# Window attention: projections and values interleaved with the scores, output products put directly behind one another

## The chip, the cores and the metric

The kernel runs on one core of one Trainium2 chip. The metric is device time in microseconds (us) of one execution; lower is better. Engines: PE (TensorE, matrix products and transposes), DVE (VectorE), ACT (ScalarE), POOL (GpSimd) and SP (SyncE, which here only issues DMAs). Each engine runs its own instruction list strictly in the order written; they meet only at semaphores.

## The reference

The program is a two-layer gated decoder on x of 16 batches x 128 channels x 1024. Only the first block matters here, cut to its core:

```python
x = x + tanh(g_xattn[0]) * L0_xattn(layernorm(x), ctx, Wq, bq, Wk, bk, Wv, bv, Wo, bo)

def L0_xattn(x, cond, ...):              # B=16, C=128, T=1024, 8 heads of 16, window 16
    q = Wq @ x + bq;  k = Wk @ cond + bk;  v = Wv @ cond + bv
    k_win, v_win = windows of 16 positions around each t, zero padded
    dots = einsum('bhdt,bhdtw->bhtw', q, k_win) * hd**-0.5
    attn = softmax(dots, axis=-1)
    out  = einsum('bhtw,bhdtw->bhdt', attn, v_win)
    return Wo @ out + bo
```

Behind it follow a feed-forward block with fake quantization, a second attention over the same context, and a SwiGLU feed-forward block with low-rank additions. They take most of the time and the change doesn't touch them.

## The kernel before

`gated_decoder` calls one function for each stage, and a stage begins when the one ahead has ended. `window_attention` (L54 to L480) is the first. It treats one batch after the other; a batch is a 128x1024 tile. Its loop runs b from -2 to 15 on every engine, and one turn of the loop (a "round" below) works on several batches at once: it projects batch b+2, takes scores and softmax of batch b+1, and attends and writes batch b. DVE also normalizes x of batch b+3 (`stats`, `norm`).

Of one batch, in order: `project(n, 1, a)` makes half a of the keys and `project(n, 0, a)` of the queries (one 128x512 product each), which ACT moves from the single PSUM bank `prj` to SBUF with the bias (`key`, `query`). `values(n, a)` makes half of the values in the same bank, and DVE moves them to `vt` (`value`). Since all six products of a batch share `prj`, each waits until the one ahead has been moved out. SP copies the keys by 8 DMAs into `kbd`, one block for each head (`spread_keys`), stores `vt` to DRAM (`store_values`) and reads it back by 8 DMAs into `vbd` (`spread_values`), which needs the store to have landed.

`scores(n, t)`, t from 0 to 7, multiplies 128 positions of q with `kbd` into one of three PSUM banks `sps`; ACT copies the middle third to `sc` (`middle`), DVE puts the two other thirds in by two predicated copies (`select`). When all eight are in, DVE takes the largest (`largest`, L337), subtracts it (`shift`, L341), ACT takes the exponential (L277), and DVE sums and inverts (`sums`). PE transposes the weights (`turn`), DVE masks them (`mask_p`), and PE multiplies with `vbd` in eight steps (`attend`, 12 small products each) into `pvp`. DVE divides `pvp` by the sums (`normalize`, L353, tile `on`), PE transposes `on` (`output`, L445), ACT copies the result to `o` (L274), PE multiplies with Wo (`final`, L451), and DVE adds bias and x (`result`, L359).

The order of the work is the order in which each engine's block is written. On PE a round is: `turn(b)`; two keys projections between three scores; `attend` and the other scores in alternation; the two queries projections; the transposes of `output(b)`; the two `values`; `final(b)`. So the queries projections stand between the last `attend` and the transposes of `on`, and the values between these transposes and `final`. Each `scores(n, 0)` waits until all 8 key DMAs of batch n have landed (semaphore `kb`). DVE has one row of order: mask, eight selects, largest, normalize, shift, stats, value 0, sums, value 1, norm, result. SP has: store y, load x, load cond, spread keys, store values, spread values.

Of the kernel before, what the change touches and what calls it, by code (L numbers as in the profile page):

```python
# [53 lines left out]
def window_attention(nc, x_in, ctx_in, gates, wq, wk, wv, wo, bq, bk, bv, bo, x_out):  # L54
# [11 lines left out]
    with ExitStack() as ctx:  # L66
# [54 lines left out]
        def there(n):  # L121
            return 0 <= n < B

        @block.sync
        def _(sp):
# [53 lines left out]
            for b in range(-2, B):  # L179
                if b >= 1:  # L180
                    store(b - 1)
                    if there(b + 3):
                        load_x(b + 3)
                if b >= -1 and there(b + 3):
                    load_cond(b + 3)
                if there(b + 2):
                    spread_keys(b + 2)
                    store_values(b + 2)
                    spread_values(b + 2)
            store(B - 1)  # L190
            sp.wait_ge(S["out"], 16 * B)
# [42 lines left out]
        @block.scalar  # L234
        def _(act):
            act.wait_ge(S["consts"], 16 * 10)
            act.activation(g[:, 1:2], g[:, 0:1], ACT.Tanh).then_inc(S["gate"], 1)
            act.wait_ge(S["gate"], 1)

            act.activation(w4[:, 3, :], w4[:, 3, :], ACT.Identity, scale=g[:, 1:2]).then_inc(S["gate"], 1)  # L240
            act.activation(bias[:, 3:4], bias[:, 3:4], ACT.Identity, scale=g[:, 1:2]).then_inc(S["gate"], 1)
            act.wait_ge(S["c1"], 5)

            def query(n, a):
                act.wait_ge(S["pq"], 2 * n + a + 1)
                past(act, "s", NK * (n - 1))
                act.activation(q[n % 2][:, 512 * a:512 * a + 512], prj[:, :], ACT.Identity, bias=bias[:, 0:1]).then_inc(S["sbq"], 1)

            def key(n, a):
                act.wait_ge(S["pk"], 2 * n + a + 1)  # L250
                past(act, "kb", 16 * H * n)
                act.activation(kp[:, PAD + 512 * a:PAD + 512 * a + 512], prj[:, :], ACT.Identity, bias=bias[:, 1:2]).then_inc(S["sbk"], 1)

            def middle(n, t):
                i = NK * n + t
                act.wait_ge(S["s"], i + 1)
                past(act, "pt", n)
                past(act, "sum", n)
                act.copy(sc[:, t, :, :], sps[:, i % RING, 0:NM * P].rearrange("p (h k c) -> p h k c", h=H, k=NM)[:, :, 1, :]
                         ).then_inc(S["sa"], 1)  # L260

            for b in range(-2, B):
                for t in range(NK):
                    if there(b + 2) and t < 2:
                        key(b + 2, t)
                    if there(b + 1):
                        middle(b + 1, t)
                if there(b + 2):
                    for a in range(2):
                        query(b + 2, a)  # L270
                if there(b):
                    act.wait_ge(S["ot"], b + 1)
                    past(act, "wo", b)
                    act.copy(o[:, :], tps[:, :]).then_inc(S["oe"], 1)  # L274
                if there(b + 1):
                    act.wait_ge(S["sub"], b + 2)
                    act.activation(sc[:, :, :, :], sc[:, :, :, :], ACT.Exp, scale=SCALE).then_inc(S["ex"], 1)  # L277

        @block.vector
        def _(dve):  # L280
# [51 lines left out]
                dve.tensor_tensor(vt[:, 4 * a:4 * a + 4, :], prj[:, :].rearrange("p (k c) -> p k c", c=P),  # L332
                                  bvr[:, :].unsqueeze(1).to_broadcast([P, 4, P]), ALU.add).then_inc(S["sbv"], 1)

            def largest(n):
                dve.wait_ge(S["sel"], NK * n + NK)
                dve.tensor_reduce(mx[:, :], scu, AX.X, ALU.max).then_inc(S["mx"], 1)  # L337

            def shift(n):
                dve.wait_ge(S["mx"], n + 1)  # L340
                dve.tensor_tensor(scu, scu, mx[:, :].unsqueeze(2).to_broadcast([P, NK * H, W]), ALU.subtract).then_inc(S["sub"], 1)  # L341

# [19 lines left out]
            for b in range(-2, B):  # L362
                if there(b):
                    mask_p(b, 0)
                    mask_p(b, 1)
                for t in range(NK):
                    if there(b + 1):
                        select(b + 1, t)
                if there(b + 1):
                    largest(b + 1)  # L370
                if there(b):
                    normalize(b)
                if there(b + 1):
                    shift(b + 1)
                if there(b + 3):
                    stats(b + 3)
                if there(b + 2):
                    value(b + 2, 0)
                if there(b + 1):
                    sums(b + 1)  # L380
                if there(b + 2):
                    value(b + 2, 1)
                if there(b + 3):
                    norm(b + 3)
                if there(b):
                    result(b)

        @block.tensor
        def _(pe):
            def project(n, i, a):  # L390

                if i == 0:
                    pe.wait_ge(S["sbk"], 2 * n + 2) if a == 0 else pe.wait_ge(S["sbq"], 2 * n + 1)
                    pe.wait_ge(S["xn"], n + 1)
                    src = xn[:, 512 * a:512 * a + 512]
                else:
                    past(pe, "sbv", 2 * n) if a == 0 else pe.wait_ge(S["sbk"], 2 * n + 1)
                    pe.wait_ge(cl[n % 2], 16 * (n // 2) + 16)
                    src = cond[:, n % 2, 512 * a:512 * a + 512]
                pe.matmul(prj[:, :], w4[:, i, :], src, start=True, stop=True).then_inc(S["pq" if i == 0 else "pk"], 1)  # L400

            def values(n, a):
                pe.wait_ge(S["sbq"], 2 * n + 2) if a == 0 else pe.wait_ge(S["sbv"], 2 * n + 1)
                for k in range(4):
                    m = pe.matmul(prj[:, P * k:P * k + P], cond[:, n % 2, P * (4 * a + k):P * (4 * a + k) + P], w4[:, 2, :],
                                  start=True, stop=True)
                m.then_inc(S["pv"], 1)
# [33 lines left out]
            def output(b):  # L441
# [2 lines left out]
                for t in range(NK):  # L444
                    m = pe.transpose(tps[:, P * t:P * t + P], on[:, P * t:P * t + P], ident[:, :])  # L445
                m.then_inc(S["ot"], 1)

            def final(b):
                pe.wait_ge(S["oe"], b + 1)
                for c in range(2):  # L450
                    m = pe.matmul(pvp[:, 512 * c:512 * c + 512], w4[:, 3, :], o[:, 512 * c:512 * c + 512], start=True, stop=True)  # L451
# [5 lines left out]
            for b in range(-2, B):  # L457
                if there(b):
                    turn(b)
                for t in range(3):  # L460
                    if there(b + 2) and t < 2:
                        project(b + 2, 1, t)
                    if there(b + 1):
                        scores(b + 1, t)
                for t in range(NK):
                    if there(b):
                        attend(b, t)
                    if there(b + 1) and t < NK - 3:
                        scores(b + 1, t + 3)

                if there(b + 2):
                    for a in range(2):
                        project(b + 2, 0, a)
                if there(b):
                    output(b)
                if there(b + 2):
                    for a in range(2):
                        values(b + 2, a)
                if there(b):
                    final(b)  # L480

def layer_norm_steps(nc, dve, S, n, src, st, mv, rstd_ready, tag=""):

# [1875 lines left out]
```

## Time and profile before

| | us |
|---|---|
| median of 3 runs | 3690.51 (3680.06 to 3694.82) |
| the profiled execution's own time | 3690.51 |
| its span | 3688.8 |
| window attention in that span | 0 to about 413 |
| PE busy in the span | 3280.7 (89%) |
| DVE busy | 1443.8 (39%) |
| ACT busy | 874.9 (24%) |

The span is the stretch from the first to the last instruction that the profiler recorded. "PEclk" or the granted clock is the share of full speed at which the throttle let PE run: 1.00 is 2.4 GHz, 0.50 is 1.2 GHz, a figure between them is a mean over a stretch that had both. In a timeline a row merges neighbouring instructions of one line: start, length, engine, line, operation, out<-in, shape, count, and in brackets how long the engine stood idle ahead of the row and which instruction ended that. A 128x512 product in 32 bits appears as two records. Where the next row starts before the last one's end, the drain of the one overlaps the other, so the cost of a piece of PE's work is read from start to start.

### The profile page before, as it was taken

Reading aid. Unit: us, or ns where it says so; the run is one execution under the profiler, and the core shown is the slowest. Engines: PE = TensorE matmul, PEld = TensorE weight load, DVE = VectorE, ACT = ScalarE, POOL = GpSimd, SP = SyncE. Lnnn points to the kernel's source line nnn. Section 1 sums busy time; section 2 is a strip of 40 time slices with the busy share of each in tenths; the row PEclk is TensorE's granted clock in tenths of the full one; section 3 lists DMA queues with packets and bytes.
Section 4 is the critical chain, followed back from the end, with each engine's and each line's share of the span. In section 5 each row is a group of like instructions: output and inputs, shape, how many; then the busy total and the mean of one; then the engine's idle time right before and its main releaser. Section 6 shows DMA issues by size and latency. Waiting matters only on the chain. (4 is left out here: it accounts for less than half of the span.)

```text
span 3688.8 us, 52611 instructions
## 1 busy us (share of the span) xinstructions
PE 3280.7 (89%) x21047; PEld 2516.0 (68%) x21076; DVE 1443.8 (39%) x2021; ACT 874.9 (24%) x1232; POOL 347.2 (9%) x304
## 2 busy tenths in 40 slices
PE   6999558998799977888888659999999999999999
PEld 3555436777688864555555447888888888778777
DVE  7777577772200015666666463111111111310000
ACT  2322343332211114444444221111111111200000
POOL 2000000000000012222222111111111111000000
PEclk9999779999799998999999869999999999999999
DMA  5666421211422231121111142222222222544443
GB/s 117 146 139 128 151 73 61 69 66 46 126 68 61 63 101 66 57 80 57 57 57 57 46 142 103 95 93 93 93 93 93 93 93 86 197 139 135 140 142 102
DMA packets 339441, 352.61 MB, mean 96 GB/s; under 512 B 154352, under 2 KB 261472, under 8 KB 337264
## 3 DMA queue, kind: packets, MB, share of 16 engines
q1 hardware_dynamic: 339312, 350.79, 30.5%
q8 instruction: 93, 1.52, 0.2%
q14 instruction: 36, 0.29, 0.0%
HBM read 215.23 MB, written 126.97 MB: 93 GB/s over the span
## 5 line engine op out<-in xcount | busy, mean ns | idle before, releaser
L2228 PE MATMUL g_ps<-g_xs,g_wt 128*128 128x512 f32 x4128 | 958.9, 392 | 0.0
L2228 PEld LDWEIGHTS g_ps<-g_xs,g_wt 128*128 128x128 f32 x4128 | 775.5, 189 | 161.1
L2284 PE MATMUL g_ps<-g_wd,g_h 128*128 128x512 f32 x2016 | 465.4, 393 | 7.3 <-DMA g_h<-g_hidden 4.0
L2284 PEld LDWEIGHTS g_ps<-g_wd,g_h 128*128 128x128 f32 x2016 | 382.5, 190 | 89.7 <-DMA g_h<-g_hidden 5.1
L2146 DVE SCALAR_TENSOR_TENSOR g_act_out<-g_ps,g_g,g_act_out 128x512 f32<-128x512 f32 (+1 forms) x88 | 66.1, 751 | 691.7 <-ACT g_act_out L2078 691.6
L1626 PEld LDWEIGHTS a_tps<-a_ident,a_e 128*128 128x128 f32 x1024 | 111.6, 143 | 200.6 <-issue 178.8
L1503 ACT ACTIVATE a_e<-a_e 128x1024 f32<-128x1024 f32 x128 | 135.4, 1058 | 400.4 <-DVE a_e L1577 400.4
L1626 PE MATMUL a_tps<-a_ident,a_e 128*128 128x128 f32 x1024 | 140.0, 280 | 95.7 <-ACT a_pt L1491 95.7
L2078 ACT ACTIVATE g_act_out<-g_ps 128x512 f32<-128x512 f32 (+1 forms) x88 | 52.5, 597 | 655.8 <-PE g_ps L2228 655.8
L1279 PE MATMUL kv_gps<-kv_xh,kv_wh 128*128 128x512 f32 x512 | 200.5, 392 | 0.0
L1279 PE MATMUL kv_gps<-kv_xl,kv_wh 128*128 128x512 f32 x512 | 199.3, 389 | 0.0
L1279 PE MATMUL kv_gps<-kv_xh,kv_wl 128*128 128x512 f32 x512 | 199.2, 389 | 0.0
L1024 PE MATMUL f_gps<-f_xt,f_qwh 128*128 128x256 f32 x1024 | 194.1, 290 | 1.4 <-DVE f_xt L903 1.4
L1465 POOL TENSOR_TENSOR a_km<-a_um,a_kv 128x512 f32<-128x512 f32 x128 | 134.1, 1048 | 502.1 <-PE a_ring L1618 499.4
L2013 POOL TENSOR_TENSOR g_wt<-g_raw,g_wt 128x1024 fp32r<-128x1024 f32 x43 | 103.2, 2402 | 821.1 <-ACT g_wt L2055 821.1
L1573 DVE TENSOR_REDUCE a_mx<-a_ring 128x8 f32<-128x1024 f32 x128 | 156.2, 1220 | 32.6 <-PE a_ring L1618 32.6
L1024 PEld LDWEIGHTS f_gps<-f_xt,f_qwh 128*128 128x128 f32 x1024 | 162.0, 194 | 3.7 <-DVE f_xt L903 1.8
L2189 DVE TENSOR_TENSOR g_xb<-g_ps,g_xb 128x1024 f32<-128x1024 f32 x8 | 9.4, 1218 | 394.4 <-PE g_ps L2281 394.4
L1577 DVE TENSOR_TENSOR a_e<-a_ring,a_mx 128x1024 f32<-128x1024 f32 x128 | 156.7, 1224 | 8.1
L1618 PE MATMUL a_ring<-a_km,a_q 64*128 64x512 f32 x512 | 151.6, 670 | 8.9 <-DVE a_e L1577 5.8
L1024 PE MATMUL f_gps<-f_xt,f_qwl 128*128 128x256 f32 x512 | 145.7, 285 | 0.0
L1237 DVE TENSOR_TENSOR kv_wl<-kv_wps,kv_wh 128x1024 fp32r<-128x1024 f32 x16 | 19.6, 1224 | 320.5 <-ACT kv_wh L1170 320.5
(247 smaller groups left out, 4360.9 us busy)
## 6 DMA issues: line engine op xcount, KB each, us to landing
g_h<-g_hidden SPq DMA_DIRECT2D x176, 256.0 KB, 2.6
g_hidden<-g_h SPq DMA_DIRECT2D x84, 512.0 KB, 2.7
kv<-kv_y SPq DMA_DIRECT2D x16, 1024.0 KB, 5.7
a_kv<-kv SPq DMA_DIRECT2D x16, 1024.0 KB, 4.9
g_xb<-x SPq DMA_DIRECT2D x24, 512.0 KB, 4.2
g_down<-g_raw SPq DMA_DIRECT2D x22, 512.0 KB, 2.8
g_raw<-g_down SPq DMA_DIRECT2D x22, 512.0 KB, 4.3
g_raw<-in_L_ffn_gate_w_dram SPq DMA_DIRECT2D x21, 512.0 KB, 4.0
```

Source lines behind the costliest of these rows:

```text
L1024: m = pe.matmul(gps[:, n % 2, 0:2 * P], l[:, n, k, :], xt[c % 2][:, p, k, :], start=(k == 0 and j == 0), stop=(k == NK - 1 and j == 2))
L1279: m = pe.matmul(gps[:, c, :], l[i][:, k, :], r[:, k, 512 * c:512 * c + 512], start=(k == 0 and a == 0), stop=(k == NK - 1 and a == 2))
L1465: pool.tensor_tensor(km[:, c % 2, :, :], um[:, :].unsqueeze(2).to_broadcast([P, M, P]), kv[par][:, c, :].unsqueeze(1).to_broadcast([P, M, ...
L1503: act.activation(e[:, c % 4, :, :], e[:, c % 4, :, :], ACT.Exp, scale=SCALE).then_inc(S["ex"], 1)
L1573: dve.tensor_reduce(mx[:, c % 2, :], ring[:, sl, :, :], AX.X, ALU.max).then_inc(S["mx"], 1)
L1577: dve.tensor_tensor(e[:, c % 4, :, :], ring[:, sl, :, :], mx[:, c % 2, :].unsqueeze(2).to_broadcast([P, U, P]), ALU.subtract).then_inc(S[" ...
L1618: m = pe.matmul(rflat[:, sl, 512 * a:512 * a + 512], q[par][rows, c, :], km[rows, c % 2, :, :].rearrange("p m t -> p (m t)"), start=True, ...
L1626: m = pe.transpose(tps[:, u, :], e[:, c % 4, u, :], ident[:, :])
L2013: pool.tensor_tensor(wt[m][i][:, 1, :], raw[m][:, :], wt[m][i][:, 0, :], ALU.subtract).then_inc(S["wl"], 1)
L2146: dve.scalar_tensor_tensor(out=hf[rows, :], in0=src, scalar=g[rows, 1:2], in1=sg[rows, :], op0=ALU.mult, op1=ALU.mult).then_inc(S["hf"], 1)
L2228: w = pe.matmul(gps[:, c % 2, m, :], wt[m][i][:, l, ks], xs[c][:, r, k, :], start=(k == 0 and a == 0), stop=(k == NK - 1 and a == 2))
L2284: w = pe.matmul(to, tile[:, p % RING, l, cols], wd[f][:, r, os], start=(f == 0 and a == 0), stop=False)
```

## The change

Only `window_attention` is changed, and only in order; the same operations are issued on the same tiles, as many of each.

- PE: queries are projected first and keys second, the four projections of batch b+2 now stand one ahead of each of the first scores of batch b+1 (the fourth ahead of the first `attend`). The two `values` stand in the alternation of `attend` and scores, behind steps 1 and 4. `output(b)` and `final(b)` are one function and follow directly on the last `attend`.
- ACT: query and key moves are interleaved with the score copies in the new order; the exponential stands ahead of the copy of `o`.
- DVE: `value` 0 and 1 stand behind selects 4 and 7; `largest` and `shift` are one function and stand ahead of `normalize`.
- SP: the values are stored ahead of the 8 key DMAs.
- The waits for `prj` follow the new order: query, key, value.

```diff
@@ SP
                 if there(b + 2):
+                    store_values(b + 2)
                     spread_keys(b + 2)
-                    store_values(b + 2)
                     spread_values(b + 2)
@@ ACT
-                for t in range(NK):
-                    if there(b + 2) and t < 2:
-                        key(b + 2, t)
+                for i in range(4):
+                    if there(b + 2):
+                        (query, key)[i // 2](b + 2, i % 2)
                     if there(b + 1):
+                        middle(b + 1, i)
+                if there(b + 1):
+                    for t in range(4, NK):
                         middle(b + 1, t)
-                if there(b + 2):
-                    for a in range(2):
-                        query(b + 2, a)
+                    act.wait_ge(S["sub"], b + 2)
+                    act.activation(sc[:, :, :, :], sc[:, :, :, :], ACT.Exp, scale=SCALE).then_inc(S["ex"], 1)
                 if there(b):
                     act.wait_ge(S["ot"], b + 1)
                     past(act, "wo", b)
                     act.copy(o[:, :], tps[:, :]).then_inc(S["oe"], 1)
-                if there(b + 1):
-                    act.wait_ge(S["sub"], b + 2)
-                    act.activation(sc[:, :, :, :], sc[:, :, :, :], ACT.Exp, scale=SCALE).then_inc(S["ex"], 1)
@@ DVE
                 for t in range(NK):
                     if there(b + 1):
                         select(b + 1, t)
+                    if there(b + 2) and t in (4, 7):
+                        value(b + 2, t // 7)
                 if there(b + 1):
-                    largest(b + 1)
+                    shift(b + 1)
                 if there(b):
                     normalize(b)
-                if there(b + 1):
-                    shift(b + 1)
                 if there(b + 3):
                     stats(b + 3)
-                if there(b + 2):
-                    value(b + 2, 0)
                 if there(b + 1):
                     sums(b + 1)
-                if there(b + 2):
-                    value(b + 2, 1)
@@ PE
-                for t in range(3):
-                    if there(b + 2) and t < 2:
-                        project(b + 2, 1, t)
-                    if there(b + 1):
-                        scores(b + 1, t)
+                for i in range(4):
+                    if there(b + 2):
+                        project(b + 2, i // 2, i % 2)
+                    if there(b + 1) and i < 3:
+                        scores(b + 1, i)
                 for t in range(NK):
                     if there(b):
                         attend(b, t)
                     if there(b + 1) and t < NK - 3:
                         scores(b + 1, t + 3)
-
-                if there(b + 2):
-                    for a in range(2):
-                        project(b + 2, 0, a)
+                    if there(b + 2) and t in (1, 4):
+                        values(b + 2, t // 4)
                 if there(b):
                     output(b)
-                if there(b + 2):
-                    for a in range(2):
-                        values(b + 2, a)
-                if there(b):
-                    final(b)
```

PE, the end of a full round and the head of the next, before. `w_sps` are scores, `w_pvp<-w_vbd` is `attend`, `w_prj<-w_xn` the queries, `w_prj<-w_cond` the keys, `w_prj<-w_w,w_cond` the values, `w_tps<-w_ident,w_on` the transposes of `output`, `w_pvp<-w_o` is `final`, `w_tps<-w_ident,w_sc` is `turn`.

```order
L417 MATMUL w_sps<-w_kbd,w_q 32x384 x4
L436 MATMUL w_pvp<-w_vbd,w_p 32x128 x36
L400 MATMUL w_prj<-w_xn,w_w 128x512 x2
L445 MATMUL w_tps<-w_ident,w_on 128x128 x8
L405 MATMUL w_prj<-w_w,w_cond 128x128 x8
L451 MATMUL w_pvp<-w_o,w_w 128x512 x2
L425 MATMUL w_tps<-w_ident,w_sc 128x128 x8
L400 MATMUL w_prj<-w_cond,w_w 128x512
L417 MATMUL w_sps<-w_kbd,w_q 32x384 x4
```

And the same stretch of PE in the changed kernel:

```order
L410 MATMUL w_sps<-w_kbd,w_q 32x384 x4
L398 MATMUL w_prj<-w_w,w_cond 128x128 x4
L429 MATMUL w_pvp<-w_vbd,w_p 32x128 x36
L438 MATMUL w_tps<-w_ident,w_on 128x128 x8
L442 MATMUL w_pvp<-w_o,w_w 128x512 x2
L418 MATMUL w_tps<-w_ident,w_sc 128x128 x8
L393 MATMUL w_prj<-w_xn,w_w 128x512
L410 MATMUL w_sps<-w_kbd,w_q 32x384 x4
```

The queries stood between the last `attend` and the transposes of `on`, and all values between those and `final`; now nothing stands at either place.

DVE, from the selects of one round to its masks in the next, before:

```order
L322 COPY_PREDICATED w_sc<-w_pick,w_sps 128x128 x16
L337 TENSOR_REDUCE w_mx<-w_sc 128x64
L353 TENSOR_TENSOR w_on<-w_pvp,w_rs 128x1024
L341 TENSOR_TENSOR w_sc<-w_sc,w_mx 128x1024
L284 BN_STATS w_st<-w_x 128x6 x2
L286 BN_AGGR w_mv<-w_st 128x2
L288 TENSOR_SCALAR w_mv<-w_mv 128x1
L332 TENSOR_TENSOR w_vt<-w_prj,w_bvr 128x512
L345 TENSOR_REDUCE w_sm<-w_sc 128x64
L347 RECIPROCAL w_rs<-w_sm 128x64
L332 TENSOR_TENSOR w_vt<-w_prj,w_bvr 128x512
L293 TENSOR_SCALAR w_xn<-w_x,w_mv,w_rstd 128x1024
```

And in the changed kernel:

```order
L321 COPY_PREDICATED w_sc<-w_pick,w_sps 128x128 x6
L331 TENSOR_TENSOR w_vt<-w_prj,w_bvr 128x512
L336 TENSOR_REDUCE w_mx<-w_sc 128x64
L338 TENSOR_TENSOR w_sc<-w_sc,w_mx 128x1024
L350 TENSOR_TENSOR w_on<-w_pvp,w_rs 128x1024
L283 BN_STATS w_st<-w_x 128x6 x2
L285 BN_AGGR w_mv<-w_st 128x2
L287 TENSOR_SCALAR w_mv<-w_mv 128x1
L342 TENSOR_REDUCE w_sm<-w_sc 128x64
L344 RECIPROCAL w_rs<-w_sm 128x64
L292 TENSOR_SCALAR w_xn<-w_x,w_mv,w_rstd 128x1024
```

`on` (L353, now L350) stood behind one instruction after the last select; now it stands behind three: a value move, the largest and the subtraction.

SP in one round, before (`w_kbd` are the keys, `w_values` the stored values):

```order
L137 DMA x<-w_y 128x1024
L128 DMA w_x<-in_x_dram 128x1024
L133 DMA w_cond<-in_ctx_dram 128x1024
L150 DMA w_kbd<-w_kp 16x1040 x8
L143 DMA w_values<-w_vt 128x8x128
L157 DMA w_vbd<-w_values 16x65x16 x8
```

And in the changed kernel:

```order
L137 DMA x<-w_y 128x1024
L128 DMA w_x<-in_x_dram 128x1024
L133 DMA w_cond<-in_ctx_dram 128x1024
L143 DMA w_values<-w_vt 128x8x128
L150 DMA w_kbd<-w_kp 16x1040 x8
L157 DMA w_vbd<-w_values 16x65x16 x8
```

The key DMAs are now queued behind the store of the values, and so behind its wait for the second value move.

## Rows read from the trace of the kernel before

**Rows 1.** Busy time in a quiet round: length, PE, PEld, DVE, ACT, POOL, clock.
```profile
75.94:98.02 22.08, 20.52 (x301) 12.66 (x300) 17.87 (x32) 6.85 (x14) 0.55 (x1) 1.00 0.68 145
```

**Rows 2.** PE's waits from 64 to 361 us: in total, times, longest.
```profile
PE w_prj L405 <- DVE w_vt L332: 16.0, 13, 3.4
PE w_prj L400 <- ACT w_q L247: 10.1, 13, 0.8
```

**Rows 3.** Timeline of PE over one quiet round; idle ahead in brackets.
```profile
246.72 0.83 PE L417 MATMUL w_sps<-w_kbd,w_q 128*32 128x384 f32 x8
247.36 2.15 PE L436 MATMUL w_pvp<-w_vbd,w_p 128*32 128x128 f32 x72
249.44 1.13 PE L400 MATMUL w_prj<-w_xn,w_w 128*128 128x512 f32 x2
...
255.19 1.16 PE L405 MATMUL w_prj<-w_w,w_cond 128*128 128x128 f32 x8 [0.78 <-DVE w_vt L332]
256.18 1.88 PE L451 MATMUL w_pvp<-w_o,w_w 128*128 128x512 f32 x4
257.90 1.04 PE L425 MATMUL w_tps<-w_ident,w_sc 128*128 128x128 f32 x8
258.78 1.02 PE L400 MATMUL w_prj<-w_cond,w_w 128*128 128x512 f32 x2
259.73 0.85 PE L417 MATMUL w_sps<-w_kbd,w_q 128*32 128x384 f32 x8
260.58 1.12 PE L400 MATMUL w_prj<-w_cond,w_w 128*128 128x512 f32 x2
261.63 1.50 PE L417 MATMUL w_sps<-w_kbd,w_q 128*32 128x384 f32 x16
...
268.81 0.83 PE L417 MATMUL w_sps<-w_kbd,w_q 128*32 128x384 f32 x8
```

**Rows 4.** Timeline of DVE: a late x, then the round of rows 3.
```profile
228.96 1.29 DVE L284 BATCH_NORM_STATS2 w_st<-w_x 128x6 f32<-128x512 f32 x2 [3.24 <-DMA w_x<-in_x_dram]
...
248.59 1.22 DVE L337 TENSOR_REDUCE w_mx<-w_sc 128x64 f32<-128x1024 f32 x1
249.72 1.21 DVE L353 TENSOR_TENSOR w_on<-w_pvp,w_rs 128x1024 f32<-128x1024 f32 x1
...
254.44 0.69 DVE L332 TENSOR_TENSOR w_vt<-w_prj,w_bvr 128x512 f32<-128x512 f32 x1 [0.68 <-PE w_prj L405]
```

**Rows 5.** Timeline of DVE: the largest of batches 0, 1, 14 and 15.
```profile
47.52 1.22 DVE L337 TENSOR_REDUCE w_mx<-w_sc 128x64 f32<-128x1024 f32 x1
66.62 1.22 DVE L337 TENSOR_REDUCE w_mx<-w_sc 128x64 f32<-128x1024 f32 x1
...
362.91 1.22 DVE L337 TENSOR_REDUCE w_mx<-w_sc 128x64 f32<-128x1024 f32 x1
384.73 1.22 DVE L337 TENSOR_REDUCE w_mx<-w_sc 128x64 f32<-128x1024 f32 x1
```

**Rows 6.** Timeline of PE in the last full round.
```profile
387.13 1.09 PE L445 MATMUL w_tps<-w_ident,w_on 128*128 128x128 f32 x8 [1.48 <-DVE w_on L353]
389.33 3.48 PE L451 MATMUL w_pvp<-w_o,w_w 128*128 128x512 f32 x4 [1.10 <-ACT w_o L274]
```

**Rows 7.** Busy time and granted clock in that stretch.
```profile
389.00:393.00 4.00, 3.67 (x8) 1.76 (x9) 1.93 (x3) 1.23 (x2) 0.00 (x0) 0.58 0.00 0
```

**Rows 8.** Timeline of SP's queue: start, length, line.
```profile
222.85 6.32 SPq L150 DMA_DIRECT2D w_kbd<-w_kp  x8
...
247.65 5.36 SPq L150 DMA_DIRECT2D w_kbd<-w_kp  x8
257.76 0.38 SPq L143 DMA_DIRECT2D w_values<-w_vt  x1
```

**Rows 9.** The 128 key DMAs of L150, from issue to landing.
```profile
DMA to landing us min/median/max: 2.3/3.7/5.4
```

**Rows 10.** Timeline of PE at the start.
```profile
21.77 2.05 PE L400 MATMUL w_prj<-w_xn,w_w 128*128 128x512 f32 x2 [3.99 <-DVE w_xn L293]
```

More of the change, by code:

```diff
@@ L333, in value, with shift @@
                                   bvr[:, :].unsqueeze(1).to_broadcast([P, 4, P]), ALU.add).then_inc(S["sbv"], 1)
-            def largest(n):
+            def shift(n):
                 dve.wait_ge(S["sel"], NK * n + NK)
                 dve.tensor_reduce(mx[:, :], scu, AX.X, ALU.max).then_inc(S["mx"], 1)
-            def shift(n):
                 dve.wait_ge(S["mx"], n + 1)
@@ L392, in project @@
                 if i == 0:
-                    pe.wait_ge(S["sbk"], 2 * n + 2) if a == 0 else pe.wait_ge(S["sbq"], 2 * n + 1)
+                    past(pe, "sbv", 2 * n) if a == 0 else pe.wait_ge(S["sbq"], 2 * n + 1)
                     pe.wait_ge(S["xn"], n + 1)
@@ L396, in project @@
                 else:
-                    past(pe, "sbv", 2 * n) if a == 0 else pe.wait_ge(S["sbk"], 2 * n + 1)
+                    pe.wait_ge(S["sbq"], 2 * n + 2) if a == 0 else pe.wait_ge(S["sbk"], 2 * n + 1)
                     pe.wait_ge(cl[n % 2], 16 * (n // 2) + 16)
@@ L402, in values @@
             def values(n, a):
-                pe.wait_ge(S["sbq"], 2 * n + 2) if a == 0 else pe.wait_ge(S["sbv"], 2 * n + 1)
+                pe.wait_ge(S["sbk"], 2 * n + 2) if a == 0 else pe.wait_ge(S["sbv"], 2 * n + 1)
                 for k in range(4):
@@ L446, in output @@
                 m.then_inc(S["ot"], 1)
-            def final(b):
                 pe.wait_ge(S["oe"], b + 1)
```

## The prediction
> **What bounds the kernel now.** I read the page's slices first: window attention is the first 413 us of 3688.8, and the change touches nothing else. Then the busy time from one `turn` to the next. In a quiet round of 22.08 us PE is busy for 20.52, DVE for 17.87, ACT for 6.85, at full clock [rows 1]: PE is the engine that sets the round, with under 2 us of waits. PE's waits say which: for the value moves of DVE, 16.0 us over 13 rounds, and for the query moves of ACT, 10.1 us, 0.78 each [rows 2]. The others wait for PE. The timeline of PE then gives what each piece costs, from start to start [rows 3]. The reader is to see there that nearly all of the round is back to back, and that PE has work between the last `attend` (247.36) and the transposes of `on`, and again between these and `final`.
>
> Quiet rounds last 22.09 (246.72 to 268.81 [rows 3]). The mean is 22.79: the largest of batch 1 starts at 66.62, that of batch 14 at 362.91, 13 rounds [rows 5]. The excess of 0.7 is mostly a late x: in one round `stats` waits 3.24 us for its DMA, and value 0 stands behind it [rows 4].
>
> **One round of the changed kernel, at full clock.** I count from the start of the last `scores` (246.72 in rows 3), t = 0, to the next such start.
> - Value product 1 starts at 0.64 (246.72 to 247.36) and takes 0.99 (255.19 to 256.18) on PE; its last record ends at 0.64 + 1.16 = 1.80. The three last `attend` steps run from 1.63 and take 2.08 (247.36 to 249.44): PE is through at 3.71 [rows 3].
> - DVE: before, the largest starts at 1.87. Now the value move stands ahead: it starts at 1.84 and lasts 0.69; back to back, DVE's instructions overlap a little (the largest lasts 1.22, the next starts after 1.13 [rows 4]), so the largest starts at 2.45. The subtraction must wait for the largest to be written, 2.45 + 1.22 and a few hundredths: 3.71. `normalize` follows after 1.13 at 4.84 and ends at 6.05.
> - PE idles from 3.71 to 6.1, 2.4 us. The queries projections that covered this are gone.
> - The transposes of `on` start at 6.1. From them to `final` it takes 2.20, of which PE idles 1.10 (387.13 to 389.33 [rows 6]), since ACT's copy of `o` now has no value product over it. `final` starts at 8.3 and takes 1.72 (256.18 to 257.90); `turn` starts at 10.0 and takes 0.88 [rows 3]. The exponential, now ahead of the copy, needs the subtraction (4.9) and about 1 us of ACT, which is free: no cost.
> - Four pairs of projection and next item: before, 0.95 and 0.85, then 1.05 (starts at 258.78, 259.73, 260.58 and 261.63 [rows 3]). Now 0.95 + 3 x (0.85 + 1.05) = 6.65 for four projections and three scores: to 17.55. The 0.2 more for a score ahead of a projection is the wait for ACT's move, the old 0.78 shortened by the score.
> - From there `attend`, scores, `attend`, scores, value product 0, then `attend`, scores, `attend`, scores, `attend`, and the last scores start. A step is 0.65 (261.63 to 268.81 holds 11 of them [rows 3]): 9 x 0.65 + 0.99 = 6.84, t = 24.39. DVE's selects idle 0.65 us a pair, and value move 0 (0.69) goes into one of these holes.
>
> So 24.4 against 22.09 quiet and 22.79 mean. What goes is 2 x 0.78 of waits and the late x (SP is through with a batch's DMAs early enough to load x a full round ahead); what comes is 2.4 + 1.1 of idle PE and 4 short waits, and the largest 0.58 later.
>
> **The clock.** In the last full round of before, PE already waits for `on` (1.48) and for `o` (1.10), because no projections are left to fill. There `final` lasts 3.48 instead of 1.88 [rows 6, 3], and the granted clock of 389 to 393 is 0.58, so most of it at 1.2 GHz [rows 7]. Each changed round has 2.4 and 1.1 of idle. I expect the fall in nearly each. If it hits `final` it costs 1.6; if it hits the transposes only, at most their own 1.0. I take 1.3: a round of 25.7.
>
> The Trainium skill, page "TensorE: Matmul & The Clock Gate", section "Why this matters for your kernels", asks only to avoid long idle gaps between bursts of matmuls, longer than any single one here. By it the clock would stay up and the round be 24.4, the first rival below. The trace speaks against it: rows 6 and 7 show the fall behind gaps of 1.48 and 1.10.
>
> **The keys.** SP now waits for value move 1 (ends at 2.5), stores (0.38), and starts the 8 key DMAs at 3.0. They took 5.36 and 6.32 to issue [rows 8], about 4.8 and 5.7 to the start of the last, which lands 2.3 to 5.4 later [rows 9]: 10.1 to 14.1. Before they started at 0.93. PE needs them at 10.9 + 0.95 = 11.85, or 13.15 with the slower clock. I take 0; bounds 0 and 1.0 on average. This is a new tie: they are no longer clear of the path.
>
> **Start.** Before, the last scores of batch 0 start at 47.52 - 1.87 = 45.65 [rows 5]. The queries could not start before 21.77 [rows 10], while the keys were done by then. Now four projections and the value product run from 21.77 in steps of 2.85 (half clock, 2.05 and 0.78 of waiting): value product 1 starts at 36.0, its move ends at 38.8. Only then come `stats` and `norm` of batch 1 (3.2 us: its queries start at 42.1) and the store of the values and the keys of batch 0: from 39.3 until 44.0, landed at 46.3 to 48. The scores of batch 0 start at 46.5 and need 12.53 - 5 x 0.65 = 9.3 at full clock (12.53 = 24.39 - 11.86), and about 2 more, since PE comes from idle: 57.7. That is 12 later; bounds 10 and 14.
>
> **Second round.** There is no `on` yet. `turn` waits for the exponential (about t = 6), the queries for `norm` (9.2), the scores for the keys (11.5): 11.5 + 12.5 + 2 of lower clock = 26.0 against 66.62 - 47.52 = 19.1 [rows 5]. 7 more; bounds 5 and 9.
>
> **End.** From the largest of batch 14 to that of batch 15 it was 21.82 [rows 5]; now 21.5 to 22.5: 0. In the last full round `normalize` stands behind the subtraction, 1.13 later: 1.
>
> **Sum.** 12 + 7 + 13 x (25.7 - 22.79 = 2.9) = 38, + 0 + 1 = 58. The profiled execution took 3690.5, the same as the median: 3748. No later stage changes.
>
> **Rivals.**
> 1. The clock stays up. Rounds of 24.4 (24.6 with some wait for keys): 13 x 1.7 = 22, start 10, second round 5, end 1: 3728. For it: the quiet round has two waits of 0.78 and stays at clock 1.00 [rows 1, 3]. Against: rows 6 and 7.
> 2. The clock falls twice in a round, or the keys land after PE wants them at either clock: another 1.6 or 1 to 2 each round: 3770. For it: the upper landing of 5.4 [rows 9], and a second idle stretch behind each first one. Against: 1.1 us alone is little.
> 3. Faster, by one mechanism: the projections and values fill holes in the alternation. It decides if PE in truth waits there for ACT's copies, so that a product put in is free, and if `normalize` then is ready by t = 3.7, when the last `attend` ends. The round would lose the two kinds of waits, 26.1 / 13 = 2.0 [rows 2], and the late x, 0.7: 20.1, which is 13 x 2.7 = 35 less. The start and the second round still cost at least 10 + 5: 3670, 0.55% under before. For it: DVE idles 0.65 for each pair and PE has four fewer long waits. Against: PE's rows there follow back to back, and DVE needs a largest, a subtraction and a division between the last select and the transposes, 3.5 us, over which PE has three `attend` steps, 2.1.
> 4. About the same: `normalize` overlaps the last `attend` steps better than I count, rounds stay at 22.79 or lose a little, and only the start is paid: 3690 to 3705.
>
> **How the numbers follow.** My forecast 0.59, rival 1 0.17, rival 2 0.12, rival 3 0.06 (of which 0.01 lands within 0.5%), rival 4 0.06. The forecast's own range is 3737 to 3762, by the bounds of the start, the second round, and 1.0 to 1.6 for the clock. The range for 8 in 10 reaches to rival 1 and most of rival 2: 3722 to 3770. A change under 0.5% (18 us) can't be told from none here. Faster 0.05, same 0.07, slower 0.88.
>
> **What would show it.** Right: in each middle round PE idles about 2.4 us for DVE's `on` and 1.1 us for ACT's `o`, `final` lasts over 3 us in most of them, the granted clock is below full speed behind most of these gaps, the wait of `stats` for x is gone, and the largest of batch 0 starts near 60. Wrong: no idle ahead of the transposes (rival 3); `final` at 1.88 throughout (rival 1); PE waiting for `kbd` in most rounds ahead of the first scores (rival 2); rounds of under 23 us by any way.

## The result: 1.6% slower, and the profile after

The changed kernel takes 3746.54 us (median of 4 runs, 3743.29 to 3751.39) where the kernel before takes 3685.28 beside it (4 runs): ratio 1.0161, 95% interval 1.0137 to 1.0185. Forecast were 3748, which is 58 more than the 3690.5 that the kernel before took in its first runs; beside the 3685.3 measured here the change costs 61. The forecast difference is 3 too low, and the nearer match of 3748 is partly luck.

The stage ends with the last `result` of DVE. Timeline of DVE before:

```profile
409.95 1.28 DVE L359 SCALAR_TENSOR_TENSOR w_y<-w_pvp,w_bias,w_x 128x1024 f32<-128x1024 f32 x1 [5.72 <-PE w_pvp L451]
```

And after:

```profile
472.61 1.28 DVE L356 SCALAR_TENSOR_TENSOR w_y<-w_pvp,w_bias,w_x 128x1024 f32<-128x1024 f32 x1 [5.76 <-PE w_pvp L442]
```

Window attention ended at 411.2 us of the span before (409.95 + 1.28) and ends at 473.9 now. That is 62.7 us more; the span grew by 56.7 (3688.8 to 3745.5), since the stages behind, which are the same code, happened to be 6 us shorter in this execution. Over all traces here these stages vary from 3268 to 3282 us, so a time is good to some 7 us and the stage itself is the sharper measure, though it comes from one trace of each kernel: two kernels that are the same up to there (the changed one and a1 below) differ by 1.7 us in their first 85.

The largest of a batch (now L336) marks each round, to be laid beside [rows 5]. Timeline of DVE after, start and length:

```profile
61.27 1.21 DVE L336 TENSOR_REDUCE w_mx<-w_sc 128x64 f32<-128x1024 f32 x1
86.65 1.21 DVE L336 TENSOR_REDUCE w_mx<-w_sc 128x64 f32<-128x1024 f32 x1
...
424.01 1.21 DVE L336 TENSOR_REDUCE w_mx<-w_sc 128x64 f32<-128x1024 f32 x1
446.82 1.22 DVE L336 TENSOR_REDUCE w_mx<-w_sc 128x64 f32<-128x1024 f32 x1
```

| part | before | after | more | forecast |
|---|---|---|---|---|
| start, to the first largest | 47.52 | 61.27 | 13.8 | 12 |
| second round | 19.10 | 25.38 | 6.3 | 7 |
| 13 middle rounds | 13 x 22.79 | 13 x 25.95 | 41.1 | 38 |
| last round with scores | 21.82 | 22.81 | 1.0 | 0 |
| from there to the end | 26.50 | 27.07 | 0.6 | 1 |
| stage | 411.2 | 473.9 | 62.7 | 58 |

Next, what a middle round looks like where PE had [rows 3]. Timeline of PE after, one quiet round (from 240.86 to 265.74) and the head of the next:

```profile
240.86 0.83 PE L410 MATMUL w_sps<-w_kbd,w_q 128*32 128x384 f32 x8
...
247.08 1.09 PE L438 MATMUL w_tps<-w_ident,w_on 128*128 128x128 f32 x8 [2.20 <-DVE w_on L350]
249.28 1.99 PE L442 MATMUL w_pvp<-w_o,w_w 128*128 128x512 f32 x4 [1.10 <-ACT w_o L276]
251.10 1.04 PE L418 MATMUL w_tps<-w_ident,w_sc 128*128 128x128 f32 x8
251.97 1.02 PE L393 MATMUL w_prj<-w_xn,w_w 128*128 128x512 f32 x2
...
258.64 0.86 PE L429 MATMUL w_pvp<-w_vbd,w_p 128*32 128x128 f32 x24
...
265.74 0.83 PE L410 MATMUL w_sps<-w_kbd,w_q 128*32 128x384 f32 x8
266.50 1.16 PE L398 MATMUL w_prj<-w_w,w_cond 128*128 128x128 f32 x8
267.59 2.17 PE L429 MATMUL w_pvp<-w_vbd,w_p 128*32 128x128 f32 x72
271.96 1.09 PE L438 MATMUL w_tps<-w_ident,w_on 128*128 128x128 f32 x8 [2.20 <-DVE w_on L350]
274.16 3.66 PE L442 MATMUL w_pvp<-w_o,w_w 128*128 128x512 f32 x4 [1.10 <-ACT w_o L276]
277.66 1.04 PE L418 MATMUL w_tps<-w_ident,w_sc 128*128 128x128 f32 x8
```

PE stands idle for 2.20 us ahead of the transposes of `on` and 1.10 ahead of `final`. Both brackets are the same in all 13 middle rounds: 28.6 and 14.3 us in the view of waits (total, times, longest), in the place of the 16.0 and 10.1 of [rows 2]:

```profile
PE w_tps L438 <- DVE w_on L350: 28.6, 13, 2.2
PE w_pvp L442 <- ACT w_o L276: 14.3, 13, 1.1
```

DVE shows why `on` comes late: the value move stands between the last select and the largest, and the subtraction between the largest and `on`, where [rows 4] had `on` second.

```profile
267.70 0.69 DVE L331 TENSOR_TENSOR w_vt<-w_prj,w_bvr 128x512 f32<-128x512 f32 x1
268.31 1.21 DVE L336 TENSOR_REDUCE w_mx<-w_sc 128x64 f32<-128x1024 f32 x1
269.55 1.22 DVE L338 TENSOR_TENSOR w_sc<-w_sc,w_mx 128x1024 f32<-128x1024 f32 x1
270.69 1.22 DVE L350 TENSOR_TENSOR w_on<-w_pvp,w_rs 128x1024 f32<-128x1024 f32 x1
```

In the second of these rounds `final` lasts 3.66, in the first 1.99, with the same two gaps ahead. The busy time by stretch (length, PE, PEld, DVE, ACT, POOL, granted clock, DMA) puts the two rounds side by side:

```profile
243.42:268.31 24.89, 21.59 (x312) 12.32 (x304) 18.00 (x33) 6.95 (x14) 0.55 (x1) 1.00 0.62 129
268.31:294.86 26.55, 23.25 (x312) 12.88 (x304) 17.98 (x32) 6.96 (x14) 0.55 (x1) 0.94 0.60 121
```

The clock fell in the second and not in the first, and PE's busy time tells the price: 23.25 against 21.59, 1.7 us. The quiet round is 21.59 of work and 3.30 of idle, the two gaps and nothing else. The quiet round of before was 20.52 of work and 1.56 of idle [rows 1], so of the 2.8 that it grew, 1.7 is more idle time and 1.1 is PE itself taking longer over the same products. Of that 1.1, start to start, 0.4 is that two more scores stand ahead of a projection (0.85 each instead of 0.65) and 0.3 that the value products stand between scores and `attend`; most of the rest lies beside the two gaps, where no next product overlaps the end of the last one. Of the 13 rounds 5 are quiet (24.88), 7 last 26.4 to 26.6, and one, with `final` at 3.78 and the transposes slowed to 1.92 as well, 27.62.

### The profile page after: what moved, and what is told of

It reads as the page before. It is cut to its first block and busy times, and to the rows that moved or that the text cites. A ratio compares the mean times of both kernels' runs of the same rounds, so it can differ in the third digit from the quotient of the medians.

```text
span 3745.5 us, 52611 instructions
## 1 busy us (share of the span) xinstructions
PE 3309.1 (88%) x21047; PEld 2513.9 (67%) x21076; DVE 1446.6 (39%) x2021; ACT 877.1 (23%) x1232; POOL 347.6 (9%) x304
```

## Experiments

The stage's end, as above, stands beside the times. d1 and d3 were timed on a chip where the kernel before took 3672.3, and c1 to c3 on one where it took 3687.1; times are compared by ratio, and mechanisms by the rounds. The rounds and the stage's end are those of one trace of each kernel.

| kernel | us | ratio (95%) | quiet round | mean of 13 | stage ends |
|---|---|---|---|---|---|
| before | 3685.3 | 1 | 22.09 | 22.79 | 411.2 |
| changed | 3746.5 | 1.0161 (1.0137 to 1.0185) | 24.88 | 25.95 | 473.9 |
| a1 gaps filled | 3726.4 | 1.0114 (1.0095 to 1.0132) | 24.88 | 24.88 | 452.3 |
| a2 `on` and `o` first | 3736.1 | 1.0129 (1.0102 to 1.0157) | 24.93 | 25.21 | 458.6 |
| d1 a2, and xn early | 3722.0 | 1.0132 (1.0113 to 1.0150) | 24.03 | 24.29 | 447.5 |
| a3 keys first | 3742.4 | 1.0151 (1.0133 to 1.0169) | 24.88 | 25.94 | 468.2 |
| d3 a3, and first norm early | 3738.4 | 1.0171 (1.0149 to 1.0193) | 24.88 | 26.04 | 465.1 |
| b1 before, `final` joined | 3711.4 | 1.0070 (1.0045 to 1.0094) | 24.64 | 24.65 | 439.9 |
| c2 before, PE refilled | 3682.8 | 0.9989 (0.9976 to 1.0001) | 22.19 | 22.37 | 406.4 |
| c3 before, statistics moved | 3672.5 | 0.9955 (0.9940 to 0.9971) | 22.09 | 22.09 | 399.5 |
| c1 c2 and c3 together | 3668.6 | 0.9943 (0.9925 to 0.9961) | 21.48 | 21.61 | 398.4 |

### a1: is it the clock?

```diff
+            def fill(tile, groups):
+                for k in range(4 * groups):
+                    pe.matmul(tile[:, P * (k % 4):P * (k % 4) + P], w4[:, 0, :], w4[:, 2, :], start=True, stop=True)
             def output(b):
+                fill(tps, 2)
                 pe.wait_ge(S["on"], b + 1)
...
                 m.then_inc(S["ot"], 1)
+                fill(pvp, 1)
                 pe.wait_ge(S["oe"], b + 1)
```

> The changed kernel with junk products put into PE's two idle stretches of each round: 8 products of 128x128 (about 2 us) ahead of the wait for on, 4 (about 1 us) ahead of the wait for o. No order or wait is changed, so only the clock can move. Uncovered waits and clock (my theory): the clock no longer falls, each round becomes the quiet 24.9 us instead of the mean 25.95, 13 x 1.07 = 14 us less, about 3732. Rival, that the slower rounds of 26.4 to 27.6 come from something else than the idle PE (late DMAs, the store ahead of the keys): no change, 3746, or a few us more if the junk overruns the waits.

Measured: 3726.44. The filled tiles are overwritten by the next product, so nothing but PE's idle time changed. Waits, then the busy time over the 13 rounds:

```profile
PE w_tps L443 <- DVE w_on L350: 3.1, 14, 0.2
PE w_pvp L448 <- ACT w_o L276: 2.9, 14, 0.2
```
```profile
84.94:408.38 323.44, 317.88 (x4224) 196.51 (x4216) 233.84 (x404) 90.39 (x182) 7.13 (x13) 1.00 0.61 126
```

The granted clock is 1.00 throughout and 323.44 / 13 is 24.88: each round is the quiet one, though PE does 3 us more work in it. So the 1.07 us between the mean and the quiet round was the clock, all of it, and the idle PE brought it down. The stage ends 21.6 earlier rather than 14, and 6.0 of that is the clock in the last round with scores (22.81 became 20.18, granted clock 0.85 and 1.00) and in the tail (27.07 became 23.69, 0.81 and 1.00). The other 1.7 is not the fill's. The first filled product starts at 86.33, behind the largest of batch 1, and the start (60.09 instead of 61.27) and the second round (24.85 instead of 25.38) lie ahead of it:

```profile
86.33 2.05 PE L436 MATMUL w_tps<-w_w 128*128 128x128 f32 x16
```

There the two programs are the same; PE's products in those parts merely reached their shorter length one or two microseconds sooner in one trace than in the other. So the fill is worth 19.9 us.

### a2 and d1: shorten the wait for `on`

a2, on DVE and ACT of the changed kernel:

```diff
                 if there(b + 1):
-                    shift(b + 1)
+                    largest(b + 1)
                 if there(b):
                     normalize(b)
+                if there(b + 1):
+                    shift(b + 1)
@@ ACT: the copy of o ahead of the exponential
```

> The changed kernel with normalize again ahead of the subtraction on DVE, and the copy of o again ahead of the exponential on ACT; PE and SP as changed. My theory: the wait for on falls from 2.20 to about 1.06 in each round, 13 x 1.14 = 15 us less, and some of the clock falls go too, up to 14 more: 3717 to 3731, likeliest 3724. Rival (the alternation of projections, values, scores and attend is what became slow, the tail is only where its slack shows): 3746. If the later exponential now holds turn: 3740 to 3750.

Measured: 3736.11, and a quiet round of 24.93, no shorter than 24.88. My reckoning of the quiet round was wrong. The time is 10 us lower, but its interval overlaps that of the changed kernel; in the traces the stage ends 15.3 us sooner. Timeline of PE:

```profile
289.83 1.09 PE L443 MATMUL w_tps<-w_ident,w_on 128*128 128x128 f32 x8 [1.35 <-DVE w_on L353]
292.02 1.98 PE L447 MATMUL w_pvp<-w_o,w_w 128*128 128x512 f32 x4 [1.10 <-ACT w_o L274]
293.84 1.04 PE L423 MATMUL w_tps<-w_ident,w_sc 128*128 128x128 f32 x8
295.55 1.10 PE L398 MATMUL w_prj<-w_xn,w_w 128*128 128x512 f32 x2 [0.66 <-DVE w_xn L293]
```

The gap ahead of `on` fell from 2.20 to 1.35, not to 1.06 (`normalize` now is early enough to wait for the last `attend`, 0.31 on DVE), and a new gap of 0.66 stands ahead of the first query product, which waits for `xn`. With the exponential behind the copy of `o`, DVE's sums and then its norm come later, and the changed order needs `xn` first thing in the round. What the smaller gaps do bring is the clock: only 5 of 13 rounds are long (25.5 to 25.7, since the wait for `xn` takes up part of a slower `final`), mean 25.21 against 25.95, 10 us over the 13 rounds.

d1 adds to a2 that the statistics of x are taken between the selects, ahead of the largest, and the norm directly behind the subtraction:

```diff
+                    if there(b + 3) and t in (5, 6):
+                        half_stats(b + 3, t - 5)
+                        if t == 6:
+                            whole_stats(b + 3)
...
-                if there(b + 3):
-                    stats(b + 3)
+                if there(b + 3):
+                    norm(b + 3)
                 if there(b + 1):
                     sums(b + 1)
-                if there(b + 3):
-                    norm(b + 3)
```

> The kernel with normalize and the copy of o first (3736, quiet rounds 24.93, where PE waited 1.35 for on, 1.10 for o and then 0.66 for xn), and in addition the statistics of x put behind selects 5 and 6 of the round before, the norm behind the subtraction. If the xn wait took the place of the shorter wait for on (my reading): quiet rounds of 24.2, and with a few clock falls 3722 to 3730. Rival (something else, such as the longer alternation, holds 24.9): rounds stay at 24.9 and the time at 3736.

Measured: 3722.04 beside 3672.3, so by ratio (1.0132) no better than a2; by the trace, quiet rounds of 24.03, the `xn` wait gone and the stage 11 us shorter. The reading of the new wait holds; the time does not confirm the gain, since the kernel before was 13 us faster on that chip, for which I have no trace. With all three repaired on ACT and DVE the quiet round of the interleaved order is still 1.9 us longer than that of before: 0.9 by idle time (the gaps of 1.35 and 1.10, which no other work covers, against 1.56), 1.05 by PE's longer work (21.58 against 20.53). The clock fell in 2 of the 13 rounds, where a2 with the same two gaps had 5.

### a3 and d3: the start

a3 puts `spread_keys` ahead of `store_values` on SP again.

> The changed kernel with the key DMAs again ahead of the store of the values on SP. My theory: only the start gains, where PE waited 2.7 us for the keys of batch 0; middle rounds had no wait for keys: 3742 to 3746. Rival (the store ahead of the keys is what costs): the rounds return to about 23 and the time to 3700.

Measured: 3742.39. The middle rounds are unchanged (24.88 quiet, 25.94 mean); the first largest comes at 57.24 instead of 61.27. Timeline of DVE:

```profile
57.24 1.21 DVE L336 TENSOR_REDUCE w_mx<-w_sc 128x64 f32<-128x1024 f32 x1
```

The scores of batch 0 start 2.6 us sooner (44.07 instead of 46.71), which is the wait for the keys. From there to the largest it takes 13.2 instead of 14.6, and in a1, which is the changed kernel up to there, 13.6; so between 2.6 and 4.0 of the start is the order on SP. It costs the rounds nothing: the key DMAs of the changed kernel land after a median of 2.4 us, not the 3.7 of [rows 9], and PE waits for them in the start alone. d3 adds:

```diff
+                if b == -2:
+                    stats(1)
+                    norm(1)
                 for t in range(NK):
```

> The changed kernel with the key DMAs ahead of the store (3742, largest of batch 0 at 57.2, where before has 47.5), and in the first turn alone the statistics and the norm of batch 1 ahead of the value moves of batch 0. If the order of these on DVE is a term of the late start: queries of batch 1 start at 38.9 instead of 42.1 and the largest of batch 0 at 54.0, the rest of the 6.5 being the queries ahead of the keys and the projections ahead of the scores: 3738 to 3740. Rival (PE at the lower clock or the key DMAs set it): 57.2 as before.

Measured: first largest at 54.40, queries of batch 1 at 38.73. Timeline of DVE:

```profile
54.40 1.21 DVE L336 TENSOR_REDUCE w_mx<-w_sc 128x64 f32<-128x1024 f32 x1
```

The time is 3738.40, in the range named, but beside 3672.3 for the kernel before: by ratio (1.0171) it is no faster than a3 (1.0151), so the time does not confirm the 2.8 us that the trace shows. So of the 13.8 us that the start is longer, up to 4.0 are the keys behind the store, 2.8 the first norm behind the value moves. The remaining 7 were not split; the queries ahead of the keys, the projections (2.08 each there instead of 1.12 later on) and the value moves ahead of the largest are in it.

### b1: take one cover away from the kernel before

```diff
                 if there(b):
                     output(b)
+                if there(b):
+                    final(b)
                 if there(b + 2):
                     for a in range(2):
                         values(b + 2, a)
-                if there(b):
-                    final(b)
```

> The kernel before with one edit: final directly behind the transposes of output, both value products behind it. This takes away only the cover of ACT's copy of o. My theory: 1.1 us of idle PE in each of 14 rounds, 15 us more, 3700; the single gap of 1.1 is too small to bring the clock down, else up to 3720. Rival (the tail has slack that the order does not touch, since value 1 had a wait there anyway): 3685.

Measured: 3711.44, 26 us slower, where 15 were expected. The stage ends 28.7 us later. Timeline of PE in one round:

```profile
270.27 1.98 PE L451 MATMUL w_pvp<-w_o,w_w 128*128 128x512 f32 x4 [1.10 <-ACT w_o L274]
272.09 1.05 PE L405 MATMUL w_prj<-w_w,w_cond 128*128 128x128 f32 x8
273.93 1.16 PE L405 MATMUL w_prj<-w_w,w_cond 128*128 128x128 f32 x8 [0.79 <-DVE w_vt L332]
274.92 1.04 PE L425 MATMUL w_tps<-w_ident,w_sc 128*128 128x128 f32 x8
276.19 1.12 PE L400 MATMUL w_prj<-w_cond,w_w 128*128 128x512 f32 x2 [0.23 <-DVE w_vt L332]
...
281.96 0.85 PE L417 MATMUL w_sps<-w_kbd,w_q 128*32 128x384 f32 x8 [0.67 <-DVE w_sc L322]
```

The 1.10 is there, as expected. The 0.23 and 0.67 are new: `final` had also been the cover of the second value move, and with the values last, DVE's row behind them (sums, value, norm, result, masks, selects) is late for the scores. With the two waits of 0.78 that before has too, a round holds 3.6 us of idle PE, more than the 3.30 of the changed kernel, and yet the granted clock is 1.00 in all 13 middle rounds, where no gap is over 1.10. It is 0.93 in the last round with scores, behind two longer gaps:

```profile
402.39 0.86 PE L436 MATMUL w_pvp<-w_vbd,w_p 128*32 128x128 f32 x24 [1.13 <-DVE w_p L314]
404.50 1.51 PE L417 MATMUL w_sps<-w_kbd,w_q 128*32 128x384 f32 x8 [1.25 <-DVE w_sc L322]
```

### c1 to c3: what beats both

c3 changes DVE alone: the statistics and the norm of x are taken one round later, between the selects.

```diff
                 for t in range(NK):
                     if there(b + 1):
                         select(b + 1, t)
+                    if there(b + 1) and there(b + 2):
+                        if t in (1, 2):
+                            half_stats(b + 2, t - 1)
+                        if t == 3:
+                            whole_stats(b + 2)
+                        if t == 4:
+                            norm(b + 2)
...
-                if there(b + 3):
-                    stats(b + 3)
...
-                if there(b + 3):
-                    norm(b + 3)
```

> Only the DVE part: statistics and norm of x between the selects, PE as before. The late x no longer holds value 0: rounds of 22.09 without the longer ones, 13 x 0.7 = 9 us less, and the clock falls behind it gone: 3674 to 3678. If the late x was hidden anyway: 3685.

Measured: 3672.45, ratio 0.9955. Each of the 13 rounds is 22.08 to 22.10 long, and DVE no longer waits for x. The busy time over the 13 rounds:

```profile
66.58:353.73 287.15, 266.85 (x3912) 165.52 (x3904) 229.32 (x404) 89.16 (x182) 7.15 (x13) 1.00 0.66 143
```

The 9.1 us of long rounds in the trace of before (13 x 22.79 less 13 x 22.09) were the late x and the clock behind it. The stage ends 11.7 us sooner; the other 2.6 lie in the tail, where the granted clock is 0.93 instead of 0.81, and nothing shows that the edit brought that.

c2 changes only PE's order of before: the first query product two `attend` steps earlier, the second value product behind `final`.

```diff
+                    if there(b + 2) and t == 5:
+                        project(b + 2, 0, 0)
                 if there(b + 2):
-                    for a in range(2):
-                        project(b + 2, 0, a)
+                    project(b + 2, 0, 1)
                 if there(b):
                     output(b)
                 if there(b + 2):
-                    for a in range(2):
-                        values(b + 2, a)
+                    values(b + 2, 0)
                 if there(b):
                     final(b)
+                if there(b + 2):
+                    values(b + 2, 1)
```

> Only the PE part of the former: query product 0 two steps earlier, value product 1 behind final; statistics and norm of x where they were on DVE. If the fill alone is worth it: rounds of 21 to 21.5, 3665 to 3672, with the late x still there. If DVE's row from value 1 over norm and result to the masks is too long, as in the joined kernel (PE waited 0.67 for a select and 0.23 for value 1 there): 22 to 22.8 and 3675 to 3685.

Measured: 3682.76, ratio 0.9989 (0.9976 to 1.0001), no difference that can be told in the time, though the stage ends 4.8 us sooner in its trace. The quiet round is 22.19 instead of 22.09: the two waits of 0.78 went, and PE waits for the selects instead (9.9 us, 14 times), the DVE row of b1 again. c1 is both:

> The kernel before with the covers kept and its two waits for prj filled: query product 0 two attend steps earlier (its move runs beside them), query product 1 between the last attend and the transposes of on, value product 0 between these and final, value product 1 behind final; and on DVE the statistics and the norm of x put into the idle time between the selects of the next round (behind selects 1 to 4), so that a late x holds nobody. From the rows of before: last scores at t = 0, PE through with attend and both queries at 4.6, on ready at 4.3, final at 6.8, value 1 at 8.5, turn at 9.5, next last scores at 20.4 to 20.8. Against the mean of 22.79 that is 2.0 to 2.4 less over 13 rounds: 3655 to 3660 where before has 3685. Rival (as value 1 behind final was seen to push the masks in the joined kernel, DVE is the bound): rounds of 21.5 to 22, 3672.

Measured: 3668.60, ratio 0.9943. Timeline of PE in a quiet round:

```profile
240.47 1.13 PE L407 MATMUL w_prj<-w_xn,w_w 128*128 128x512 f32 x2
241.53 1.52 PE L443 MATMUL w_pvp<-w_vbd,w_p 128*32 128x128 f32 x48
242.98 1.13 PE L407 MATMUL w_prj<-w_xn,w_w 128*128 128x512 f32 x2
244.40 1.09 PE L452 MATMUL w_tps<-w_ident,w_on 128*128 128x128 f32 x8 [0.29 <-DVE w_on L357]
245.33 1.06 PE L412 MATMUL w_prj<-w_w,w_cond 128*128 128x128 f32 x8
246.59 1.99 PE L458 MATMUL w_pvp<-w_o,w_w 128*128 128x512 f32 x4 [0.21 <-ACT w_o L274]
```

The gaps are down to 0.29 and 0.21, and the round to 21.48. The forecast of 20.4 to 20.8 was too low: a projection put between `attend` steps makes the last `attend`, and so `normalize`, later by its own length, and the steps ahead of a projection and the projection itself take 0.1 more each (0.76 and 1.06). The rival of 21.5 to 22 was met in its number and not in its reason: PE is busy for 20.98 of the 21.48 and has no wait for a select or a value move left, so DVE's row does not bound these rounds. Against c3 the stage ends only 1.1 us earlier. The start is 0.9 longer, and one middle round took 23.11 at full clock, since a key product waited 1.46 us for its context:

```profile
228.70 1.10 PE L407 MATMUL w_prj<-w_cond,w_w 128*128 128x512 f32 x2 [1.46 <-DMA w_cond<-in_ctx_dram]
```

Why that load came late was not followed up. Besides, the clock fell in the last round with scores (23.12, granted 0.93, against 21.81 at 1.00 in c3) and again in the end, which takes 3 us more (371.48 to 398.39 at 0.81, in c3 375.54 to 399.47 at 0.93). Most of the gain over before is c3's; that c1 beats c3 is not shown.

## Why the prediction was right, and where its steps missed

- **Idle PE ahead of `on` and `o`.** 2.4 and 1.1 forecast, 2.20 and 1.10 measured. They are in each of the 13 rounds. a1 shows that the round does not depend on what PE does in them (24.88 with 3 us more work), a2 that 0.85 of the 2.20 is DVE's new order (it became 1.35), and b1 that the 1.10 comes as soon as no value product stands over ACT's copy.
- **Quiet round.** 24.4 forecast, 24.88 measured. Three terms were low. The value product was priced at the 0.99 from start to start that it takes between products of its own shape; between scores and `attend` it takes 1.09, and the scores ahead of it 0.76 instead of 0.64 (265.74, 266.50, 267.59 above). The stretch from the first `attend` to the last scores, which holds value product 0, so takes 7.10 instead of 6.84 (258.64 to 265.74), and the value move comes 0.12 later and `on` with it: its transposes start at t = 6.22 instead of 6.1 (240.86 to 247.08). `final` takes 1.82 instead of 1.72 behind a gap (249.28 to 251.10). The four projections were right: 6.67 for 6.65 (251.97 to 258.64).
- **The clock.** This step missed in its frequency: "nearly each" round at 1.3 was forecast, 8 of 13 fell, at 1.5 to 1.7 and once 2.7, a mean of 1.07. It and the step above missed in opposite directions, 0.5 too low and 0.2 too high, so 25.7 came near 25.95 for partly wrong reasons. That the clock fell at all was argued from one fall in the trace of before [rows 6, 7]; a1 shows it: with the gaps filled no round falls. The Trainium skill, page "TensorE: Matmul & The Clock Gate", section "Why this matters for your kernels", asks to avoid long idle gaps between bursts of matmuls; in this trace two gaps of 2.20 and 1.10, with 1.1 us of transposes between them, were enough in 8 of 13 rounds, so the measurement decides.
- **Late x.** Forecast to go, and it went: `stats` has no wait for its DMA from 64 to 420 us, where before had 9.5 us in 6 times.
- **The keys.** Forecast 0 in the middle rounds, with the start held by them: a3 shows both.
- **Start and second round.** 12 and 7 forecast, 13.8 and 6.3 measured; the queries of batch 1 started at 42.00 (42.1) and the scores of batch 0 at 46.71 (46.5). The 12 was counted to the last scores and left out that the largest now comes 0.7 later behind them (2.57 instead of 1.87); the rest is that the scores took longer.
- **Last round.** Forecast 0; 1.0 measured, and the 0 would have been wrong the other way too: at full clock, with the gaps filled, it takes 20.18, which is 1.6 less than before, and the clock adds 2.6.
- **Rivals.** Rival 1, 3728 with the clock up: with the clock held by the fill (a1) the time is 3726.4, with rounds of 24.88 for its 24.4 to 24.6, so it was near on what remains if the clock is held and wrong that it would hold by itself. Rival 2: one round of 13 (27.62) lost 2.7, some two falls' worth, and PE waited for keys in no middle round. Rival 3, that products put between scores and `attend` are free, is refuted by PE's rows: they cost their full length and 0.2; nor was `normalize` ready by t = 3.7, it started at 4.95 (265.74 to 270.69). Its 20.1 also counts the late x twice, since the 16.0 of [rows 2] holds the 3.4 of that wait. Rival 4 needed rounds of 22.79, and none was under 24.88.
- **The range.** The bounds named for it give 3740 to 3756, not 3737 to 3762; the result lies in either.

## What to carry to other kernels

Before moving work out of a place, ask what it covered there: a product between a producer's end and its consumer is not idle filling, it is the cover of two engines' latency, and moved into a stretch where PE is already back to back it takes its full length there and leaves a gap here (3.30 of idle a round, where before had 1.56). Shortening one wait of such a ring shows the next one (a2: `xn`, b1 and c2: the selects), so read the trace for the instruction that is late next before pricing the gain. Work of an engine with slack (here the statistics of x on DVE) belongs in its own holes inside the round, not in the chain at the round's end.

## What the runs showed of the hardware

Gaps that are equal in every round did not bring the clock down in every round: with 2.20 and 1.10 us of idle each, 5 rounds kept 2.4 GHz and 8 had a stretch at 1.2 GHz, in which `final` took 3.26 to 3.78 us instead of 1.98. It was 8 of 13 in the traces of a3 and d3 as well, which have the same gaps, and in a3 the rounds of 24.88, 26.4, 26.6 and 27.6 follow one another in the same order as in the changed kernel, one round later. With 1.35 and 1.10 it was 5 of 13 (a2) and 2 of 13 (d1).

The sum of idle time in a round does not decide it: b1 has 3.6 us in a round, in five gaps of which none is over 1.10, and its clock stayed at 1.00 in all 13, while the changed kernel has 3.30 in two gaps close together. Whether the length of the gaps or their nearness decides was not taken apart.

Products whose results nobody reads, put into the gaps, held the clock at 1.00 and made the stage 19.9 us shorter from the first of them on.
